# Cross-attention and expert FFN: expert matrices loaded ahead of the keys, one scale for the first, its split on TensorE and ScalarE, low parts shared out anew

## The chip, the cores and the metric

The kernel runs on one core of one Trainium2 chip. The metric is the device time of one execution in microseconds. Of three runs of the kernel before, the median was 1182.24 us (1181.6 to 1185.63).

## The reference, cut to what matters

Sixteen batches of 256 tokens, 256 features, float32. `x` goes through one causal cross-attention over `ctx` and then through a product-key expert layer with 8 heads, 64 keys per half and 4096 experts.

```python
x = x + xattn(layernorm(x), ctx, ctx, w_q, w_k, w_v)       # causal, one head of 256
xn = rmsnorm(layernorm(x)) * norm_w
q = (xn @ ffn_wq.T).reshape(b, t, 8, 2, 128)
sim1, sim2 = q[..., 0, :] . keys[:, :, 0], q[..., 1, :] . keys[:, :, 1]
s1, i1 = top_k(sim1, 8); s2, i2 = top_k(sim2, 8)           # 64 keys each
fs, pk = top_k(all 64 sums, 8)                              # expert index fi = i1 * 64 + i2
hidden = gelu(xn . expert_down[fi]) * relu(fs)
x = x + sum over picks of hidden * expert_up[fi]
```

## The kernel before

The kernel does not gather. It computes the product with all 4096 experts densely: a matrix of weights (tokens by experts, from one-hot products of the picks) is multiplied into the gelu of `z @ down`, and the result goes into `@ up`. The 4096 experts are 32 blocks of 128 (`NE`), taken as 16 pairs (`NPAIR`). Every fp32 operand of a large product is split into a float16 high part and a float16 low part.

Work is software-pipelined over passes `it` of 16 slots `k`. In a pass of the middle, four batches are in flight: the *front* of batch `it` (attention, layer norm, similarities, search for the 8 best keys per half), the *pick* stage of batch `it - 1` (sums of keys, picks, one-hot blocks, the picked weights `s_all`), the *dense* stage of batch `it - 2` (pair `k`: product with down, gelu, times weight, high part, low part, product with up, each some slots behind), and the *tail* of batch `it - 3`. Pass 0 has a front alone and the preparation of the weights, pass 1 adds the picks, pass 2 is the first dense one, and passes 16 to 18 drain. The order on each engine is written out by hand, slot by slot, with semaphores between the engines; each engine runs its list in order.

For a pair `n` in the dense stage: TensorE fills one of three banks `h_ps` with 12 matmuls (L1073); ScalarE applies gelu to its two halves (L441); VectorE multiplies by the weights (L848, `times_weight`); ScalarE copies the float16 high part `w_hi` (L424); then the low part, two slots behind the pair (`LOW_LAG`). In even slots TensorE subtracts the high part in the bank with `minus16` (L1079) and ScalarE copies the rest to `w_lo` (L431); in odd slots VectorE subtracts and writes it (L856). The product with up (L1054, L1056) comes three slots behind. TensorE may fill a bank again only when the low part of three pairs before is made (`low_part_done`).

The front uses layer norm twice: `normalise` on VectorE (`x_normalise` in slot 10 for the next batch, and for x1 in slot 7), after a Newton iteration for the inverse root (L698 to L700).

Preparation of the weights, in passes 0 and 1: the DMA queue of SyncE loads the attention weights, x and context of batch 0, `wv`, the norm row, the keys, `ffn_wq`, x of batch 1, then `expert_down` in four chunks and `expert_up` in four. The keys are turned (slot 3), multiplied with `ffn_wq` (slot 5, L1001), copied (L522), their largest value found (L596), and split into `keys_q` (L525, L609). `expert_down` has one scale per row of a block: VectorE reduces (L617), ScalarE scales 32 tiles in place (L562, `scale_down`), TensorE turns them (L1015, `turn_down`), ScalarE copies high parts with the norm's scale (L570), VectorE makes low parts (L674), from slot 10 of pass 0 to slot 4 of pass 1. `expert_up` gets one scale (`expert_scales`) and is split in pass 1 from slot 5 (`UP_FROM`), two pairs a slot: TensorE multiplies with a scaled identity (L1026), ScalarE copies (L549), TensorE subtracts (L1030), ScalarE copies (L553).

## Time and profile before

| | |
|---|---|
| median of three runs | 1182.24 us |
| profiled execution | 1181.84 us, span 1180.0 us |
| granted TensorE clock, mean over the span | 0.981 |
| TensorE matmul busy | 1103.4 us (94%) |
| VectorE busy | 1049.6 us (89%) |
| ScalarE busy | 778.3 us (66%) |
| GpSimd busy | 3.6 us |
| moved by DMA in the first fortieth of the span | 329 GB/s |

Busy times overlap between engines. A matmul's duration includes its pipeline, so several overlap and the sum of the means is larger than the time held; the starts in a timeline tell what one costs. The same holds for VectorE and ScalarE, where an instruction starts a little before the one ahead of it is reported as ended. The granted clock is a share of 2.4 GHz.

### The profile page before, as it was taken

How to read it: one execution, taken by the hardware profiler on the slowest of the kernel's cores; microseconds unless marked ns; L12 is line 12 of the kernel's file. 1: busy time of each engine (PE TensorE's matmuls, PEld its weight loads, DVE VectorE, ACT ScalarE, POOL GpSimd, SP SyncE). 2: the span in 40 equal slices, each digit the busy share in tenths (PEclk: the TensorE clock that was granted, in tenths of full speed). 3: DMA queues.
4: the chain of work that ended last, by engine and by line, in shares of the span. 5: the costliest groups of instructions: out<-in, count | busy, mean ns of one | idle time of the engine just before them, and what ended most of it. 6: DMA issues, size and time to landing. Idle time of an engine off the chain costs nothing.

```text
span 1180.0 us, 38601 instructions
## 1 busy us (share of the span) xinstructions
PE 1103.4 (94%) x15866; PEld 899.4 (76%) x15866; DVE 1049.6 (89%) x4001; ACT 778.3 (66%) x1545; POOL 3.6 (0%) x19
## 2 busy tenths in 40 slices
PE   4456989999999999999999999999999999998998
PEld 3434577888888787878888887878888887876887
DVE  1698999999999999999999999999999999999833
ACT  1273867766676767677667767677667767675754
POOL 0000000000000000000000000000000000000000
PEclk9868999999999999999999999999999999999999
DMA  9300000000000000000000000000000000000000
GB/s 329 121 1 19 3 19 3 20 12 11 20 2 29 2 28 3 20 12 19 12 2 29 3 29 3 29 3 20 11 3 28 3 19 3 10 3 10 3 11 10
DMA packets 18464, 26.98 MB, mean 23 GB/s; under 512 B 1008, under 2 KB 17264, under 8 KB 17264
## 3 DMA queue, kind: packets, MB, share of 16 engines
q1 hardware_dynamic: 18288, 24.51, 6.1%
q8 instruction: 125, 2.05, 0.7%
q14 instruction: 51, 0.42, 0.1%
HBM read 20.32 MB, written 4.19 MB: 21 GB/s over the span
## 4 chain that ended last, share of the span: by engine, by line
PE 71%; DVE 17%; ACT 7%; issue 5%; POOL 0%; DVEq 0%; POOLq 0%; ACTq 0%
PE bank L1073 23%; PE bank L1054 15%; PE bank L1105 8%; PE bank L1056 7%; PE bank L1188 6%; DVE top_at L733 2%; PE bank L1172 2%; PE bank L1145 2%; DVE hot_a L827 2%; PE bank L1079 2%; DVE bank L848 2%; PE bank L1152 2%; PE bank L1126 2%; DVE hot_j L759 1%; ACT L503 1%
## 5 line engine op out<-in xcount | busy, mean ns | idle before, releaser
L1073 PE MATMUL bank<-z,down_t 128*128 128x256 f16 x3072 | 379.3, 273 | 5.5 <-ACT w_lo L431 4.5
L1054 PE MATMUL bank<-up,w_hi 128*128 128x256 f16 x2048 | 349.5, 273 | 6.3 <-DVEq L878 5.9
L1073 PEld LDWEIGHTS bank<-z,down_t 128*128 128x128 f16 x3072 | 293.6, 98 | 61.1 <-ACT w_lo L431 12.8
L441 ACT ACTIVATE bank<-bank,gelu_scale 128x256 f32<-128x256 f32 x512 | 208.2, 444 | 188.7 <-PE bank L1073 181.3
L1056 PE MATMUL bank<-up,w_lo 128*128 128x256 f16 x1024 | 279.4, 273 | 0.0
L1054 PEld LDWEIGHTS bank<-up,w_hi 128*128 128x128 f16 x2048 | 198.9, 98 | 48.1 <-issue 11.6
L480 ACT ACTIVATE s_all<-bank,s_scale 128x512 f32<-128x512 f32 x256 | 162.2, 686 | 69.6 <-PE bank L1105 69.6
L848 DVE TENSOR_TENSOR bank<-bank,s_all 128x512 f32<-128x512 f32 x256 | 177.6, 694 | 15.5 <-ACT bank L441 10.2
L424 ACT ACTIVATE w_hi<-bank 128x512 f16<-128x512 f32 x256 | 154.6, 604 | 39.8 <-DVE bank L848 39.5
L827 DVE TENSOR_TENSOR hot_a<-codes_t,col 128x2048 f16<-128x2048 f16 x128 | 155.5, 1215 | 3.2 <-PE bank L1105 2.0
L1105 PEld LDWEIGHTS bank<-hot_b,hot_a 64*128 64x128 f16 x8192 | 110.8, 93 | 29.6 <-issue 27.5
L1105 PE MATMUL bank<-hot_b,hot_a 64*128 64x32 f16 x8192 | 123.5, 173 | 1.6 <-ACT s_all L480 1.6
L856 DVE TENSOR_TENSOR w_lo<-bank,w_hi 128x512 f16<-128x512 f32 x128 | 87.4, 683 | 41.4 <-ACT w_hi L424 41.3
L1188 PE MATMUL bank<-keys_q,z 128*128 128x512 f16 x384 | 95.0, 385 | 21.2 <-DVE z L931 21.2
L1056 PEld LDWEIGHTS bank<-up,w_lo 128*128 128x128 f16 x1024 | 100.3, 98 | 11.6
L733 DVE FIND_INDEX8 top_at<-top,sims 128x8 uint16<-128x64 f32 x512 | 100.2, 222 | 0.0
L836 DVE TENSOR_TENSOR hot_b<-hot_j,weights_t 128x1024 f16<-128x1024 f16 x128 | 88.6, 692 | 4.4
L431 ACT ACTIVATE w_lo<-bank 128x512 f16<-128x512 f32 x128 | 76.5, 598 | 0.5 <-PE bank L1079 0.5
L1188 PEld LDWEIGHTS bank<-keys_q,z 128*128 128x128 f16 x384 | 32.8, 99 | 55.6 <-issue 23.3
L735 DVE MAX8 top<-sims 128x8 f32<-128x64 f32 x512 | 67.8, 212 | 0.3 <-ACT sims L418 0.3
L831 DVE TENSOR_TENSOR hot_j<-codes_t,col 128x512 f16<-128x512 f16 x128 | 53.6, 419 | 0.0
L759 DVE FIND_INDEX8 hot_j<-best,hot_a 128x8 uint16<-128x64 f32 x256 | 50.1, 223 | 0.0
(132 smaller groups left out, 1068.5 us busy)
## 6 DMA issues: line engine op xcount, KB each, us to landing
x_in<-in_x SPq DMA_DIRECT2D x16, 256.0 KB, 2.8
q_t<-in_ctx SPq DMA_DIRECT2D x16, 256.0 KB, 2.9
s_all<-in_L_ffn_expert_down SPq DMA_DIRECT2D x4, 1024.0 KB, 11.7
s_all<-in_L_ffn_expert_up SPq DMA_DIRECT2D x4, 1024.0 KB, 19.8
out_dram<-x SPq DMA_DIRECT2D x16, 256.0 KB, 2.2
up<-in_L_ffn_w_q SPq DMA_DIRECT2D x1, 2048.0 KB, 14.2
up<-in_L_ffn_keys SPq DMA_DIRECT2D x2, 256.0 KB, 7.5
up<-in_L_xattn_w_q SPq DMA_DIRECT2D x1, 256.0 KB, 2.7
```

What stands on the lines that cost most here:

```text
L424: nc.scalar.activation(w_hi[:, n % WBUF].rearrange("p e t -> p (e t)"), h_ps[n % HBUF][:], ACT.Copy).then_inc(w_hi_ready, 1)
L441: g = nc.scalar.activation(tile, tile, ACT.Gelu, scale=gelu_scale[:, 2 * k + e : 2 * k + e + 1])
L480: s = nc.scalar.activation(tiles[:, t, :, g * GT : (g + 1) * GT], s_ps[t][:].rearrange("p (n j) -> p j n", n=GT), ACT.Copy, scale=s_scale[ ...
L733: steps.add(nc.vector.max_index(top_at[:, s, t, h, :], top[:, s, t, h, :], sims[:, t, c : c + NKEY]))
L827: hot.add(nc.vector.tensor_tensor(hot_a[:, g % 2].rearrange("p t (c e) -> p t c e", e=2), every(0, P), pairs(col[:]).unsqueeze(1).to_broad ...
L836: nc.vector.tensor_tensor(hot_b[:, g % 2], hot_j[:].unsqueeze(2).to_broadcast(runs), weights_t[:, cols].unsqueeze(3).to_broadcast([P, GT, ...
L848: nc.vector.tensor_tensor(tile, tile, s_all[:, of % 2, 2 * j : 2 * j + 2, :].rearrange("p e t -> p (e t)"), ALU.mult).then_inc(w_ready, 1)
L1054: mm(acc[t], w_hi[:, (n - UP_LAG) % WBUF, e, cols], up[:, 2 * j + e, part, :], start=(j == 0 and e == 0 and t == 0 and part == 0), stop=Fa ...
L1056: u = mm(acc[t], w_lo[:, (n - UP_LAG) % WBUF, e, cols], up[:, 2 * j + e, 0, :], start=False, stop=last, skip_group_check=True)
L1073: h = mm(h_ps[n % HBUF][:, e * NTOK : (e + 1) * NTOK], down_t[:, gp, a, j * P : (j + 1) * P], z16[:, (it + 1) % 3, zp, a, :], start=(e == ...
L1105: m = mm(s_ps[t][:, i * NE : (i + 1) * NE], hot_a[rows, g % 2, i, :], hot_b[rows, g % 2, i, part, :], start=(part == 0), stop=(part == 1))
L1188: m = mm(f_ps[c][:, :], z16[:, b % 3, zp, a, t * P : (t + 1) * P], keys_q[:, kp, a, c * BANK : (c + 1) * BANK], start=(j == 0), stop=(j == ...
```

## The change

- Loading: the norm row comes before everything but the attention weights and batch 0; the four chunks of `expert_down` follow at once, then `wv`, x of batch 1, the keys, `ffn_wq` (with a semaphore of its own) and `expert_up`.
- `expert_down`: GpSimd multiplies it by the norm row as it lands. It has one scale (largest value over all, one reduction across partitions), put into a scaled identity `ident_down`; `gelu_scale` is one number. TensorE turns with `ident_down`, subtracts the high part in the bank; ScalarE copies both parts. `scale_down`, `norm_scales` and VectorE's `low_down` go. The eight groups of two are in slots 8 (two), 11 (two) and 13 (four) of pass 0.
- `expert_up`: split from slot 2 of pass 1; `ident_up` is made by GpSimd; its scales in slot 13 of pass 0.
- Dense stage: TensorE and ScalarE make the low parts in the slots 6, 12, 13, 14 and 15 of each pass, VectorE in the other eleven. One gelu instruction per pair.
- Layer norm: ScalarE normalises, `Identity(x * rstd + offset)`; VectorE computes `offset = -mean * rstd`. For x1 this is in slot 8, for the next batch in slot 10; in pass 0 the scaled copy of z follows in slot 7.

```diff
-    UP_FROM = 5
+    UP_FROM = 2
-    LOW_DOWN = {(0, 13): 0, (0, 14): 1, (0, 15): 2, (1, 0): 3, (1, 1): 4, (1, 2): 5, (1, 3): 6, (1, 4): 7}
+    DOWN_AT = {8: (0, 2), 11: (2, 4), 13: (4, 8)}
+    LOW_LEFT = (6, 12, 13, 14, 15)
...
+            weight(norm_row, norm_w.partition_broadcast(P), norm_loaded)
+            for i in range(NCHUNK):
+                expert_piece(down_in, expert_down, down_loaded, i)
             weight(wv[:], halves(attn_wv), wv_loaded)
-            weight(norm_row, norm_w.partition_broadcast(P), norm_loaded)
+            load_x(1)
...
-            weight(ffn_wq_in, ffn_wq.rearrange("(g p) d -> p g d", p=P), keys_loaded)
-            load_x(1)
+            weight(ffn_wq_in, ffn_wq.rearrange("(g p) d -> p g d", p=P), wq_loaded)
...
+            pool.wait_ge(norm_loaded, 16)
+            for i in range(NCHUNK):
+                pool.wait_ge(down_loaded[i], 16)
+                nc.gpsimd.tensor_tensor(
+                    down_in[:, chunk(i)], down_in[:, chunk(i)],
+                    norm_row.unsqueeze(1).to_broadcast([P, NE // NCHUNK, D]), ALU.mult).then_inc(down_normed, 1)
...
+            def normalise(lane, src, ready):
+                for t in range(NT):
+                    c = lane + t
+                    nc.scalar.activation(normed[:, t, :], src(t), ACT.Identity, bias=offset[:, c : c + 1],
+                                         scale=rstd[:, c : c + 1]).then_inc(ready, 1)
+            def x_normalise(b):
+                act.wait_ge(roots_ready, b + 1)
+                act.wait_ge(x_loaded[b % 2], 16 * (b // 2 + 1))
+                after(act, front_filled, (b - 1) * FILLS + 8)
+                normalise(NT, lambda t: x_in[:, b % 2, t, :], normed_ready)
...
-                        for e in range(2):
-                            tile = h_ps[n % HBUF][:, e * NTOK : (e + 1) * NTOK]
-                            g = nc.scalar.activation(tile, tile, ACT.Gelu,
-                                                     scale=gelu_scale[:, 2 * k + e : 2 * k + e + 1])
-                        g.then_inc(gelu_ready, 1)
-                    if lagged(stages, k, LOW_LAG) and n % 2 == 0:
+                        tile = h_ps[n % HBUF][:]
+                        nc.scalar.activation(tile, tile, ACT.Gelu, scale=gelu_scale[:, 0:1]).then_inc(gelu_ready, 1)
+                    if lagged(stages, k, LOW_LAG) and k in LOW_LEFT:
                         low_part(n - LOW_LAG)
+                    if "front" in stages and k == (8 if it else 7):
+                        act.wait_ge(roots_ready, it + 2)
+                        normalise(0, lambda t: x1[:, it % 3, t, :], z_ready)
...
+                    if "following" in stages and k == 10:
+                        x_normalise(it + 1)
...
+                    if it == 0 and k in DOWN_AT:
+                        for q in range(*DOWN_AT[k]):
+                            high_down(2 * q)
+                            high_down(2 * q + 1)
+                            if q == 0:
+                                act.wait_ge(key_scale_ready, 1)
+                                nc.scalar.activation(keys_q[:, 0], keys_raw, ACT.Copy,
+                                                     scale=key_scale).then_inc(keys_hi_ready, 1)
+                            low_down(2 * q)
+                            low_down(2 * q + 1)
...
             def keys():
-                down_largest(0)
                 dve.wait_ge(keys_raw_ready, 2 * ND)
...
-                down_largest(1)
-                down_largest(2)
+                down_scales()
...
-                down_largest(3)
-                down_scales()
+                up_largest(0)
...
-                up_largest(0)
-                up_largest(1)
...
+            def offsets(lanes, steps):
+                steps.link(nc.vector.scalar_tensor_tensor(offset[:, lanes], mean_var[:, lanes, 0], -1.0, rstd[:, lanes],
+                                                          ALU.mult, ALU.mult))
+                dve.sem_inc(roots_ready, 1)
...
-                    if lagged(stages, k, LOW_LAG) and k % 2:
+                    if lagged(stages, k, LOW_LAG) and k not in LOW_LEFT:
                         low_part((it - 2) * NPAIR + k - LOW_LAG)
...
                         if it == 0 and k == 9:
+                            up_largest(1)
                             up_largest(2)
                             up_largest(3)
...
+                    if it == 0 and k in (1, 3):
+                        down_largest(k - 1)
+                        down_largest(k)
+                    if it == 0 and k == 13:
+                        up_scales()
...
+            def less_down(g):
+                pe.wait_ge(down_hi_ready, g + 1)
+                q, a = g // ND, g % ND
+                mm(down_bank(g)[:], minus16[:], down_t[:, 0, a, q * BANK : (q + 1) * BANK], start=False, stop=True,
+                   skip_group_check=True).then_inc(down_left, 1)
...
+                    if it == 0 and k in DOWN_AT:
+                        for q in range(*DOWN_AT[k]):
+                            turn_down(2 * q)
+                            turn_down(2 * q + 1)
+                            less_down(2 * q)
+                            less_down(2 * q + 1)
```

## Rows read from the trace of the kernel before

**Rows 1.** busy time by stretch: length, each engine's busy us (instructions), PEclk, DMA share, GB/s
```profile
80.00:90.00 10.00, 5.46 (x24) 4.84 (x24) 9.39 (x55) 9.83 (x21) 0.00 (x0) 0.52 0.00 1
364.50:430.30 65.80, 65.42 (x981) 53.98 (x980) 62.86 (x246) 45.92 (x92) 0.00 (x0) 1.00 0.05 14
```

**Rows 2.** the chain that ended last, one inner pass: start us, us, what
```profile
562.70 0.22 PE bank L1091 x4
...
566.90 0.22 PE bank L1079
...
611.64 1.73 PE bank L1145 x8
...
628.53 0.22 PE bank L1091 x4
```

**Rows 3.** timeline of TensorE, setup and slot 5 of an inner pass [idle before]
```profile
37.39 7.25 PE L1001 MATMUL bank<-up 128*128 128x64 f32 x64
...
66.30 6.95 PE L1188 MATMUL bank<-keys_q,z 128*128 128x512 f16 x24 [21.21 <-DVE z L931]
...
86.41 1.94 PE L1015 MATMUL bank<-ident,s_all 128*128 128x128 f32 x8 [2.73 <-ACT s_all L562]
...
109.06 0.61 PE L1091 MATMUL bank<-ident,hot_a 128*128 128x128 f16 x4 [5.65 <-DVEq L817]
...
627.05 1.48 PE L1073 MATMUL bank<-z,down_t 128*128 128x256 f16 x12 [0.36 <-ACT w_lo L431]
```

**Rows 4.** timeline of VectorE in the same inner pass
```profile
562.07 0.69 DVE L856 TENSOR_TENSOR w_lo<-bank,w_hi 128x512 f16<-128x512 f32 x1 [0.67 <-ACT w_hi L424]
562.67 0.69 DVE L848 TENSOR_TENSOR bank<-bank,s_all 128x512 f32<-128x512 f32 x1
563.59 0.70 DVE L848 TENSOR_TENSOR bank<-bank,s_all 128x512 f32<-128x512 f32 x1 [0.23 <-ACT bank L441]
...
573.14 0.16 DVE L700 SCALAR_TENSOR_TENSOR rstd<-newton,rstd 128x4 f32<-128x4 f32 x1
573.34 0.74 DVE L581 TENSOR_SCALAR normed<-x,mean_var,rstd 128x256 f32<-128x256 f32 x2
573.99 0.69 DVE L848 TENSOR_TENSOR bank<-bank,s_all 128x512 f32<-128x512 f32 x1
```

**Rows 5.** groups of instructions: shapes, count | busy us, mean ns | idle before
```profile
L441 ACT ACTIVATE bank<-bank,gelu_scale 128x256 f32<-128x256 f32 x512 | 208.2, 444 | 188.7 <-PE bank L1073 181.3
...
L503 ACT ACT_TABLE_LOAD x14 | 18.0, 1283 | 0.8 <-DVE neg_max L892 0.6
...
L1026 PE MATMUL bank<-s_all,w_hi 128*128 128x512 f32 x32 | 15.9, 626 | 0.7 <-ACT up L553 0.7
...
L570 ACT ACTIVATE down_t<-bank,w_lo 128x512 f16<-128x512 f32 x16 | 10.1, 693 | 0.2 <-PE bank L1015 0.2
```

**Rows 6.** timeline of ScalarE in the setup
```profile
44.68 2.42 ACT L522 ACTIVATE sims<-bank,w_lo 128x512 f32<-128x512 f32 x4 [8.74 <-PE bank L1001]
...
98.23 2.42 ACT L570 ACTIVATE down_t<-bank,w_lo 128x512 f16<-128x512 f32 x4
```

**Rows 7.** transfers by line: count, KB each, median us from issue to landing
```profile
up<-in_L_ffn_w_q SPq DMA_DIRECT2D x1, 2048.0 KB, 14.2
```

**Rows 8.** timeline of GpSimd in the setup
```profile
12.68 0.29 POOL L399 TENSOR_SCALAR_AFFINE_SELECT causal<-causal 128x128 bf16<-128x128 bf16 x1
```

**Rows 9.** timeline of VectorE, setup to pass 2
```profile
47.72 2.28 DVE L596 TENSOR_REDUCE w_lo<-sims 128x1 f32<-128x2048 f32 x1
...
58.81 2.35 DVE L609 SCALAR_TENSOR_TENSOR keys_q<-sims,w_lo,keys_q 128x2048 f16<-128x2048 f32 x1 [0.16 <-DVE w_lo L581]
61.08 4.47 DVE L646 TENSOR_REDUCE w_lo<-s_all 128x1 f32<-128x2048 f32 x2
...
71.87 2.12 DVE L735 MAX8 top<-sims 128x8 f32<-128x64 f32 x16 [0.25 <-ACT sims L418]
...
112.44 0.88 DVE L907 SCALAR_TENSOR_TENSOR x<-bank,inv_sum,x_in 128x256 f32<-128x256 f32 x2 [1.86 <-PE bank L1172]
...
150.16 1.23 DVE L745 TENSOR_TENSOR hot_a<-top 128x1024 f32<-128x1024 f32 x1
...
167.10 0.69 DVE L856 TENSOR_TENSOR w_lo<-bank,w_hi 128x512 f16<-128x512 f32 x1 [0.49 <-ACT w_hi L424]
```

More of the change, by code:

```diff
@@ L123, in cross_attention_and_expert_ffn @@
         newton = sb("newton", [P, 2 * NT])
+        offset = sb("offset", [P, 2 * NT])
         neg_max = sb("neg_max", [P, NT])
@@ L186, in down_bank @@
         def down_bank(g):
[L187 removed]
+            return bank[(g + 4) % TURNED]
         attn_loaded = sem("attn_loaded")
@@ L231, in cross_attention_and_expert_ffn @@
         front_filled = sem("front_filled")
+        roots_ready = sem("roots_ready")
         normed_ready = sem("normed_ready")
@@ L316, in lagged, with low_left, lows @@
             return "dense" in stages if k >= lag else "tail" in stages
+        def low_left(n):
+            return (n + LOW_LAG) % NPAIR in LOW_LEFT
+        def lows(n, left):
+            whole, rest = (n + LOW_LAG + 1) // NPAIR, (n + LOW_LAG + 1) % NPAIR
+            made = whole * len(LOW_LEFT) + sum(1 for k in LOW_LEFT if k < rest)
+            return made if left else n + 1 - made
         def flat(t):
@@ L523, in body @@
                                                          ACT.Copy, scale=norm_col[:, a : a + 1]).then_inc(keys_raw_ready, 1)
-                            act.wait_ge(key_scale_ready, 1)
-                            nc.scalar.activation(keys_q[:, 0], keys_raw, ACT.Copy,
-                                                 scale=key_scale).then_inc(keys_hi_ready, 1)
-                        if it == 0 and k == 10:
-                            for q in range(2):
-                                scale_down(q)
                         if 10 <= k < 14:
@@ L554, in body, with down_cols, high_down, low_down @@
                                                  ACT.Copy).then_inc(up_lo_ready, 1)
[L556 to L571 removed]
+            def down_cols(g):
+                return g % ND, slice(g // ND * BANK, (g // ND + 1) * BANK)
+            def high_down(g):
+                act.wait_ge(down_turned, g + 1)
+                a, cols = down_cols(g)
+                nc.scalar.activation(down_t[:, 0, a, cols], down_bank(g)[:], ACT.Copy).then_inc(down_hi_ready, 1)
+            def low_down(g):
+                act.wait_ge(down_left, g + 1)
+                a, cols = down_cols(g)
+                nc.scalar.activation(down_t[:, 1, a, cols], down_bank(g)[:], ACT.Copy).then_inc(down_lo_ready, 1)
+            x_normalise(0)
             passes(act, body)
@@ L668, in low_down @@
[L668 to L676 removed]
+                    st.link(nc.vector.tensor_reduce(up_max, up_parts, X, ALU.max))
@@ L920, in body @@
                             inverse_root(slice(0, 2 * NT if "following" in stages else NT), front)
-                            normalise(0, lambda t: x1[:, it % 3, t, :], z_ready)
+                            offsets(slice(0, 2 * NT if "following" in stages else NT), front)
                         if it == 0 and k == 7:
-                            norm_scales()
                             keys()
@@ L957, in _ @@
             inverse_root(slice(NT, 2 * NT), front)
-            x_normalise(0)
+            offsets(slice(NT, 2 * NT), front)
             passes(dve, body)
@@ L1038, in low_part_done @@
             def low_part_done(n):
-                pe.wait_ge(w_lo_odd if n % 2 else w_lo_even, n // 2 + 1)
+                pe.wait_ge(w_lo_left if low_left(n) else w_lo_taken, lows(n, low_left(n)))
             def product_with_up(it, k):
@@ L1076, in body @@
                         h.then_inc(h_filled, 1)
-                    if lagged(stages, k, LOW_LAG) and n % 2 == 0:
+                    if lagged(stages, k, LOW_LAG) and k in LOW_LEFT:
                         pe.wait_ge(w_hi_ready, n - LOW_LAG + 1)
@@ L1190, in front @@
                     fill(m)
-                    if b == 0 and i == 3:
-                        for q in range(6):
-                            turn_down(q)
-                if b == 1 and k < 2:
-                    turn_down(6 + k)
             passes(pe, body, experts)
```

185 lines of the change are left out of this document (71 added, 114 removed).

## Prediction

> **What bounds the kernel now.** I read the busy table by stretches first, then the chain of waits through one inner pass, then the timelines of TensorE and VectorE through the same pass and through the setup. The stretches [rows 1] show a repeating pass with TensorE busy for 65.4 of 65.8 us and VectorE for 62.9; ScalarE is at 45.9 and GpSimd at nothing. The chain [rows 2] gives the length of a pass: the transposes of the picks (L1091) come at 562.70 and at 628.53, so one pass is 65.83 us, and there are 13 such steps from pass 2 to pass 15. TensorE's own timeline [rows 3] has one wait in the pass, 0.36 us at slot 5, for ScalarE's low part. In the setup it has three long holes: 21.2 us before the first similarity product (66.30), 5.65 us before the transposes of the picks (109.06), and waits between the turns of the first expert matrix (2.73 before 86.41). VectorE [rows 4] is the close second: in the pass from 560 it waits 0.67 us for `w_hi` and 0.23 us for a gelu, 0.90 us in all, and nothing else is left, because the rest of its gaps are its own dependent steps. The bound is therefore TensorE in the passes with VectorE 0.90 us behind, and in the first 110 us a serial path through VectorE and ScalarE.
>
> **Passes, TensorE.** `LOW_LEFT` has five slots where eight stood, so three products with `minus16` go. One of 512 columns holds the chain for 0.22 us (566.90 in [rows 2]). 3 x 0.22 = 0.66 us, and the 0.36 us wait at slot 5 goes too, since the low part awaited there (slot 2's) moves to VectorE: TensorE alone would need 65.83 - 0.66 - 0.36 = 64.81 us.
>
> **Passes, VectorE.** It takes three more low parts: a low part starts at 562.07 and its follower at 562.67, so 0.60 each, 1.80 us [rows 4]. It loses four normalisations: two occupy 573.34 to 573.99, 0.65, so 1.30 us for four. It gains one dependent step for `offset`, 0.20 us by the steps at 573.14 and 573.34. Net +0.70. Its work without waits is 65.83 - 0.90 + 0.70 = 65.63 us. This is more than TensorE's 64.81, so VectorE becomes the bound and most of TensorE's gain turns into waits for it; I expect them at the picks, since the extra low parts of slots 0, 2 and 4 stand ahead of `encode`. A pass should last about 65.6: 0.25 us less, 3.3 us over 13 (I take the value a little under the sum since the wait at 563.59 is shortened by the merged gelu as well). Bounds: 64.81, 13.3 us over 13, if VectorE's small gaps absorb the added work; 66.3, 6 us lost, if both engines wait for each other in turn.
>
> **Passes, ScalarE.** A gelu pair holds it for 0.81 us (two of 444 ns, overlapped); one of 512 columns is bounded by 0.69, the duration of the plain copy L570, and 0.81, so about 0.1 us less per slot [rows 5]. Three low copies less, about 1.5 us; two pairs of normalisations more, 0.81 each by the gelu's row, also with a scale from a tile. ScalarE is idle for 20 of 66 us, so this costs nothing by itself. Behind the normalisation of slot 8, which waits for `roots_ready`, stand the high part and the copy of the first picked block; that high part waited for VectorE anyway. Without that cover each normalisation would cost 0.81.
>
> **Setup until the picks of pass 1.** The key copies start at 44.68 [rows 6]; I expect this unchanged if three things arrive in time. First, `ffn_wq` now queues behind the 4.2 MB of the first expert matrix: it was issued as the eighth transfer at about 4.8 and landed 14.2 later, at 19.0 us [rows 7]; 4.2 MB at the first slice's 329 GB/s are 12.7 more, 31.7, and it is needed at 37.39 [rows 3]. Second, GpSimd multiplies 4 x 2048 elements by the norm row. No row shows that operation. Its slowest comparable row is 0.29 us for 128 columns [rows 8]: charged per element this is 4.7 us for 2048, four from 13.1 end at 31.9; the lower bound is a VectorE reduction of the same width, 2.28 [rows 9], ending at 22.2. I take 4.7, as that row is GpSimd's own: VectorE then reduces the last quarter by 36.5, ahead of x1, which it forms when TensorE passes on to L1001, at 37.4. The Trainium skill, GPSIMD Engine Reference, section 3.1 Elementwise, gives 4497 ns for a two-input operation on 2048 fp32 and keeps such work on VectorE as its rule; with it the four end at 31.1. Third, `normed` comes from ScalarE before TensorE has turned the context, a few tenths of slack.
>
> VectorE from its key reduction (47.72) [rows 9]: it is free at once now and starts 0.5 earlier; two expert reductions ahead of the key scale go (2.2 each, 4.4, by the pair at 61.08); the scales of the expert matrix come in front (about six small steps, +1.3); from the key scale to the keys' low part the reduction and row scales give way to two copies on ScalarE (-1.1); two reductions ahead of z's low part go (4.4). The first similarity product moves from 66.30 to 57.0-57.2. Three reductions of the second matrix follow (6.9), so the search starts at 64.0 and not 71.87, and ends, with its second half and the up scales, at 76.3.
>
> ScalarE and TensorE from 62.5 work six groups of the first matrix, each two turns, two high copies, two subtractions, two low copies. Four copies are 2.4 us (98.23, [rows 6]) per group if TensorE keeps its upper clock (2.4 GHz); from 80 to 90 it was busy 5.5 of 10 us and granted 0.52, the lower level of 1.2 GHz [rows 1], and there two turns (86.41) take 1.94; with two subtractions of 0.44 and the hand-overs that is 3.1. I take 2.6: 67.7 after two groups, 70.4 after two similarity products, 80.8 after four more. Pass 1's front up to the scores is two turns of 0.9, three copies of 0.6, the product of 1.73 [rows 2] and scores of about 1.4, with hand-overs 6.9 us: 87.3 (80.4 + 6.9, the first turn beginning ahead of the last low copy). VectorE's work up to the picks fits beside what follows: TensorE now does six pairs of the second matrix in slots 2 to 4, each 1.0 (32 instructions, 15.9 us, 16 pairs) plus 0.22, 7.3 in all, with the value product and the probabilities about 2.4: it reaches the picks' transposes at 97.0. Before: 109.06. That is 12.0 us.
>
> From there, the product behind the transposes runs at the upper clock (-1.3), so slot 6 on VectorE starts at 99.1 and not at 112.44. Up to pass 2 it took 37.7 us; two pairs of normalisations less and `offset` are -1.1 and a shorter wait for TensorE, which has ten pairs left instead of sixteen, -0.5: 14.9 us ahead at pass 2. There two low parts come in before slot 5 (+1.2) and a 0.5 us wait goes (167.10, [rows 9]): 14.2. Bounds of this term: 9 (lower clock everywhere, 3.1 per group) and 20 (2.4 per group, up pairs hidden).
>
> **End.** Pass 17 has no front and is TensorE's: -0.66; the drain of pass 15 into 16 is VectorE's, with three low parts more and two less, +0.6. Together 0.
>
> **Sum.** 14.2 + 3.3 + 0 = 17.5. The profiled execution took 1181.84 (span 1180.0), so 1164.3; the median of the runs is 0.4 higher, 1182.24, hence 1165.
>
> **Rivals.**
> *Passes stay TensorE's.* For it: it had only one wait in a pass, and three products are gone. Against it: VectorE's 0.90 us of slack and 0.70 more work. Passes of 64.8 give 13.3 for 3.3: 1155.
> *Passes get longer by coupling.* Extra low parts at slots 0, 2, 4 delay the picks by about 0.7 us before ScalarE's codes and the one-hot blocks. For it: VectorE had only 0.90 us spare. Against: TensorE did not wait for the picks in that pass, and VectorE does other work for 3 us before it needs the codes. At +0.4 us a pass: 1181.84 - 14.2 + 5.2 = 1173.
> *The setup gives little.* The turn groups alternate in lockstep at the lower clock and the up pairs stand in front of the picks: 9 or less for 14.2: 1169; with GpSimd above 5.5 us per quarter ((37.4 - 2.3 - 13.1)/4), x1 is delayed by four times the excess, and at 7 us that is 6 us more: 1175.
> *Table loads (slower).* If Identity were not in gelu's table set, each of the two normalisation places per pass would need a load of 1.28 us there and one back [rows 5]: 5.1 us per pass, of which 13 passes exposed cost 67, for 1231; it decides from 17.5/13 = 1.35 us exposed per pass. Against: Copy stands between Exp and Gelu everywhere without a load of its own; 14 loads stand at the Exp line, one a pass. The Trainium skill, ScalarE: Activation LUTs, section Table sets, says identity is in every set; by that nothing is added.
> *The edits cancel.* All of the 17.5 would be gone with GpSimd at 9.9 us a quarter: 1182.
>
> **How the numbers follow.** Forecast, 1159 to 1170 as its own range: 0.52. TensorE-bound passes: 0.14. Coupling: 0.14. Little from the setup: 0.10. Cancel: 0.05. Table loads or a coupling above 1.35 us per pass: 0.05. The range 1154 to 1176 takes in both bounds of the passes and most of the third rival. About 0.3% (3.5 us) is what a measurement here can tell from no change: faster than 1178.7 is 0.88, within 0.07, slower 0.05.
>
> **What would show it.** First similarity product near 57; picks' transposes of pass 1 near 97; the step between such transposes 65.6 with TensorE waiting 0.5 to 0.8 us for VectorE in it and VectorE waiting under 0.3; GpSimd's multiplications ending by 35 us; no more than 30 table loads. Wrong if the passes' length moves by more than 0.5 us either way, or if x1's step in the setup is later than 40 us.

## The result, and the profile after

The changed kernel takes 1165.57 us (median of 4 runs, 1164.66 to 1166.70); the kernel before, run beside it, 1181.92 (4 runs, 1176.11 to 1185.63). The ratio is 0.988, with a 95% interval of 0.985 to 0.991. The profiled execution after took 1165.47 (span 1163.7), the one of before 1181.84 (span 1180.0), so 16.3 us are to be found.

Three times mark where they lie: the transposes of the picks in pass 2, the same in pass 15, and the end of the span. This table is worked out from TensorE's timeline in each profile.

| | picks of pass 1 | picks of pass 2 | one pass (13 of them) | pass 15 to the end | span |
|---|---|---|---|---|---|
| before | 109.06 | 167.57 | 65.83 | 156.7 | 1180.0 |
| after | 95.19 | 152.91 | 65.96 | 153.3 | 1163.7 |
| forecast of the difference | -12.1 | -14.2 | -0.25 | 0 | -17.5 |
| measured | -13.9 | -14.7 | +0.13 | -3.4 | -16.3 |

The total is near the forecast, and so is the setup. The passes got longer by 1.7 us over 13 where 3.3 less was forecast, and the end gave 3.4 us where nothing was forecast: a miss of 5.0 and one of 3.4 the other way, which largely cancel. That the total is only 1.2 us off is in that part luck.

The busy table by stretches of after, for one pass (it answers to [rows 1]; columns as there):

```profile
80.00:90.00 10.00, 7.98 (x39) 5.81 (x38) 9.12 (x54) 4.67 (x11) 0.00 (x0) 1.00 0.12 28
350.70:416.70 66.00, 64.80 (x976) 53.69 (x976) 63.41 (x246) 43.72 (x77) 0.00 (x0) 1.00 0.05 14
```

TensorE does 0.6 us less per pass and VectorE 0.55 more, yet the pass is no shorter. At 80 to 90 us TensorE is now at its upper clock of 2.4 GHz (granted 1.00) where it was granted 0.52. TensorE's timeline through an inner pass (it answers to [rows 2, 3]):

```profile
542.76 0.38 PE L1070 MATMUL bank<-up,w_hi 128*128 128x256 f16 x2 [0.62 <-DVEq L887]
...
548.62 0.40 PE L1109 MATMUL bank<-ident,hot_a 128*128 128x128 f16 x4
...
561.07 0.66 PE L1150 MATMUL bank<-ident,normed 128*128 128x128 f32 x4 [0.42 <-ACT normed L454]
...
614.59 0.40 PE L1109 MATMUL bank<-ident,hot_a 128*128 128x128 f16 x4
```

Its wait for ScalarE's low part is gone. In its place it waits 0.62 us at 542.76 until VectorE has added the finished sums into x (the semaphore behind L884), and 0.42 us for the normalised tile that now comes from ScalarE. VectorE in the same pass (it answers to [rows 4]):

```profile
548.72 0.69 DVE L865 TENSOR_TENSOR w_lo<-bank,w_hi 128x512 f16<-128x512 f32 x1 [0.21 <-DVE hot_a L825]
...
559.47 0.16 DVE L714 SCALAR_TENSOR_TENSOR rstd<-newton,rstd 128x4 f32<-128x4 f32 x1
559.67 0.16 DVE L718 SCALAR_TENSOR_TENSOR offset<-mean_var,rstd 128x4 f32<-128x4 f32 x1
560.05 0.69 DVE L865 TENSOR_TENSOR w_lo<-bank,w_hi 128x512 f16<-128x512 f32 x1 [0.21 <-DVE offset L718]
560.65 0.69 DVE L857 TENSOR_TENSOR bank<-bank,s_all 128x512 f32<-128x512 f32 x1
```

VectorE waits for no other engine any more. What is left in brackets is 0.21 us, three times a pass, in which a low part stands behind VectorE's own last small step: after `hot_a`, after `offset` and after `top_at`. The `offset` step therefore occupies the engine from 559.67 to 560.05, 0.38 us, though it lasts 0.16.

The setup, first TensorE, then VectorE, ScalarE and GpSimd:

```profile
20.20 1.09 PE L1150 MATMUL bank<-ident,q_t 128*128 128x128 f32 x4 [8.97 <-issue]
...
34.93 7.25 PE L1010 MATMUL bank<-up 128*128 128x64 f32 x64
...
47.96 3.78 PE L1023 MATMUL bank<-w_hi,s_all 128*128 128x128 f32 x16 [1.18 <-DVE w_hi L621]
...
57.40 2.75 PE L1212 MATMUL bank<-keys_q,z 128*128 128x512 f16 x12 [0.74 <-DVE z L939]
...
68.30 1.95 PE L1023 MATMUL bank<-w_hi,s_all 128*128 128x128 f32 x16
70.09 0.38 PE L1031 MATMUL bank<-down_t,minus 128*128 128x512 f16 x1
70.94 0.39 PE L1031 MATMUL bank<-down_t,minus 128*128 128x512 f16 x1 [0.47 <-ACT down_t L604]
71.17 1.95 PE L1023 MATMUL bank<-w_hi,s_all 128*128 128x128 f32 x16
...
95.19 0.39 PE L1109 MATMUL bank<-ident,hot_a 128*128 128x128 f16 x4
```

```profile
44.67 2.29 DVE L635 TENSOR_REDUCE w_lo<-sims 128x1 f32<-128x2048 f32 x1 [3.59 <-ACT sims L567]
...
54.30 2.35 DVE L646 SCALAR_TENSOR_TENSOR keys_q<-sims,w_lo,keys_q 128x2048 f16<-128x2048 f32 x1 [3.22 <-ACT keys_q L581]
...
64.28 2.12 DVE L744 MAX8 top<-sims 128x8 f32<-128x64 f32 x16 [0.26 <-DVE w_lo L677]
```

```profile
42.22 2.42 ACT L567 ACTIVATE sims<-bank,w_lo 128x512 f32<-128x512 f32 x4 [8.74 <-PE bank L1010]
44.52 1.10 ACT L454 ACTIVATE normed<-x,offset,rstd 128x256 f32<-128x256 f32 x2
...
51.78 0.60 ACT L604 ACTIVATE down_t<-bank 128x512 f16<-128x512 f32 x1 [1.11 <-PE bank L1023]
52.27 1.99 ACT L581 ACTIVATE keys_q<-sims,w_lo 128x2048 f16<-128x2048 f32 x1
```

```profile
11.95 17.91 POOL L426 TENSOR_TENSOR s_all<-s_all,w_hi 128x2048 f32<-128x2048 f32 x4 [8.14 <-DMA s_all<-in_L_ffn_expert_down]
```

The first similarity product stands at 57.40 where it was at 66.30 [rows 3], the search at 64.28 where it was at 71.87 [rows 9]. GpSimd's four multiplications take 17.91 us and end at 29.86. The bracket at 20.20 is a new hole: the front stands behind a wait for `wv`, whose transfer now queues behind the first expert matrix (the DMA rows have it landing 14.1 us after its issue at 6.00; the profile names no releaser, and `e5_front_early` below shows that it is this one).

The groups of instructions that answer to [rows 5]:

```profile
L1070 PE MATMUL bank<-up,w_hi 128*128 128x256 f16 x2048 | 349.1, 273 | 11.8 <-DVEq L887 11.5
L483 ACT ACTIVATE bank<-bank,gelu_scale 128x512 f32<-128x512 f32 x256 | 169.6, 663 | 183.3 <-PE bank L1089 175.7
...
L483 ACT ACT_TABLE_LOAD x15 | 19.2, 1283 | 0.3
L548 ACT ACT_TABLE_LOAD x14 | 18.0, 1283 | 0.5 <-DVE neg_max L901 0.3
L454 ACT ACTIVATE normed<-x,offset,rstd 128x256 f32<-128x256 f32 x32 | 17.5, 594 | 10.0 <-DVEq L720 10.0
```

With one more at the start these are 30 table loads, as many as before.

### The profile page after: what moved, and what is told of

Same layout as the page of the kernel before. It is cut to its first block and busy times, and to the rows that moved or that the text cites. A ratio compares the mean times of both kernels' runs of the same rounds, so it can differ in the third digit from the quotient of the medians.

```text
span 1163.7 us, 38387 instructions
## 1 busy us (share of the span) xinstructions
PE 1099.7 (95%) x15898; PEld 901.5 (77%) x15898; DVE 1045.2 (90%) x3978; ACT 739.0 (64%) x1289; POOL 22.2 (2%) x25
## 5 line engine op out<-in xcount | busy, mean ns | idle before, releaser
L1089 PEld LDWEIGHTS bank<-z,down_t 128*128 128x128 f16 x3072 | 296.9, 98 | 53.1 <-DVE w_lo L865 5.3
L483 ACT ACTIVATE bank<-bank,gelu_scale 128x512 f32<-128x512 f32 x256 | 169.6, 663 | 183.3 <-PE bank L1089 175.7
L857 DVE TENSOR_TENSOR bank<-bank,s_all 128x512 f32<-128x512 f32 x256 | 175.0, 689 | 9.9 <-ACT bank L483 7.8
L865 DVE TENSOR_TENSOR w_lo<-bank,w_hi 128x512 f16<-128x512 f32 x176 | 120.7, 686 | 35.4 <-ACT w_hi L467 25.0
L474 ACT ACTIVATE w_lo<-bank 128x512 f16<-128x512 f32 x80 | 47.1, 589 | 0.0
## 6 DMA issues: line engine op xcount, KB each, us to landing
up<-in_L_ffn_w_q SPq DMA_DIRECT2D x1, 2048.0 KB, 12.7
```

The source lines that it names most:

```text
L483: nc.scalar.activation(tile, tile, ACT.Gelu, scale=gelu_scale[:, 0:1]).then_inc(gelu_ready, 1)
L857: nc.vector.tensor_tensor(tile, tile, s_all[:, of % 2, 2 * j : 2 * j + 2, :].rearrange("p e t -> p (e t)"), ALU.mult).then_inc(w_ready, 1)
L865: nc.vector.tensor_tensor(w_lo[:, n % WBUF].rearrange("p e t -> p (e t)"), h_ps[n % HBUF][:], w_hi[:, n % WBUF].rearrange("p e t -> p (e t)"),
L1089: h = mm(h_ps[n % HBUF][:, e * NTOK : (e + 1) * NTOK], down_t[:, gp, a, j * P : (j + 1) * P], z16[:, (it + 1) % 3, zp, a, :], start=(e == ...
```

## The experiments

They ask four things: is VectorE really the bound of the passes, which of the pass edits is worth what, is the setup's gain what was forecast, and what did the setup leave lying. One table holds the measured times; the columns are those of the table above. Every median is that of four runs but for `e7_norm_vector` (10), and `b_again`, `e9_even_two_gelus` and `e8_gpsimd_twice` (1 each). The ratio is to the kernel before on the same chip.

| run | median us | ratio | picks of pass 2 | one pass | pass 15 to the end |
|---|---|---|---|---|---|
| before again, `b_again` | 1176.29 | | 162.14 | 65.82 | 156.7 |
| `e1_even` | 1162.19 | 0.985 (0.982 to 0.989) | 151.85 | 65.54 | 155.5 |
| `e2_six` | 1163.22 | 0.985 (0.982 to 0.989) | 154.62 | 65.55 | 154.9 |
| `e3_setup_only` | 1166.36 | 0.988 (0.985 to 0.992) | 152.31 | 65.82 | 157.4 |
| `e7_norm_vector` | 1178.64 | 1.000 (0.998 to 1.001) | 152.94 | 66.93 | 154.8 |
| `e9_even_two_gelus` | 1170.83 | | 154.41 | 65.90 | 157.8 |
| `e8_gpsimd_twice` | 1179.84 | | 165.42 | 65.99 | 154.7 |
| `e5_front_early` | 1163.08 | 0.988 (0.983 to 0.992) | 147.31 | 65.99 | 153.3 |
| `e6_seven_front` | 1155.31 | 0.980 (0.976 to 0.984) | 147.86 | 65.15 | 155.7 |
| `e10_even_front` | 1157.82 | 0.981 (0.977 to 0.984) | 150.78 | 65.54 | 155.5 |

**The setup alone (`e3_setup_only`).** From the changed kernel, the three pass edits are taken back: low parts in eight even slots, normalisation on VectorE (as in `e7_norm_vector` below), and two gelus.

```diff
-    LOW_LEFT = (6, 12, 13, 14, 15)
+    LOW_LEFT = (0, 2, 4, 6, 8, 10, 12, 14)
...
-                        nc.scalar.activation(tile, tile, ACT.Gelu, scale=gelu_scale[:, 0:1]).then_inc(gelu_ready, 1)
+                        for e in range(2):
+                            tile = h_ps[n % HBUF][:, e * NTOK : (e + 1) * NTOK]
+                            g = nc.scalar.activation(tile, tile, ACT.Gelu, scale=gelu_scale[:, 0:1])
+                        g.then_inc(gelu_ready, 1)
```

> The changed kernel with everything of the dense passes as before: low parts in the even slots, two gelus per pair, normalisation on VectorE without offsets; only the setup (loads, one scale, split on TensorE and ScalarE, second matrix from slot 2) is the new one. Theory, that the whole gain lies in the setup: passes of 65.83 as before, the transposes of the picks in pass 2 near 153 and not 167.6, end 14 to 15 us before 1181.8, 1167 to 1168. Rival, that the normalisation on ScalarE or the gelu carries part of the setup's gain: pass 2 later than 155, time 1170 or more.

Measured: 1166.36, with the pass back at 65.82 and the picks of pass 2 at 152.31. The setup by itself gives nearly all of the gain; the three pass edits together move the median by 0.8 us (1166.36 to 1165.57). Between the two profiles they cost 0.6 up to pass 2 and 1.8 in 13 passes and give 4.1 at the end. Of these 4.1 only 1.6 lie in the drain behind pass 16 (90.6 to 89.0); the rest lies between passes 15 and 16, where TensorE's clock was at its lower level for 6.8 us in `e3_setup_only` and not at all in the changed kernel.

**Eight low parts on TensorE (`e1_even`) and six (`e2_six`).** Only the slots, and the count that goes with them.

```diff
-    LOW_LEFT = (6, 12, 13, 14, 15)
+    LOW_LEFT = (0, 2, 4, 6, 8, 10, 12, 14)    # e1_even
+    LOW_LEFT = (6, 10, 12, 13, 14, 15)        # e2_six
...
-            whole, rest = (n + LOW_LAG + 1) // NPAIR, (n + LOW_LAG + 1) % NPAIR
-            made = whole * len(LOW_LEFT) + sum(1 for k in LOW_LEFT if k < rest)
-            return made if left else n + 1 - made
+            return sum(1 for m in range(n + 1) if low_left(m) == left)
```

> The changed kernel with the low parts in all eight even slots again (TensorE and ScalarE eight, VectorE eight). Theory, that VectorE bounds the pass of 65.97 us because of its three more low parts: VectorE's work falls by 1.8 us and a little more for three hand-overs, to some 64, TensorE is the bound again at 65.5 (65.83 less the 0.36 wait), 13 passes give 6 us, time 1159 to 1160. Rival, that the passes are held up by the normalisation on ScalarE (TensorE waits 0.42 us for it in slot 8) and not by the low parts: the pass stays at 65.8 to 66.0 and the time at 1163 to 1166.

> The changed kernel with six low parts per pass on TensorE and ScalarE (slot 10 added to 6, 12, 13, 14, 15) and ten on VectorE. Theory of the balance: VectorE falls from 65.97 to 65.3, TensorE needs 64.8 + 0.22 = 65.0, so the pass is 65.3 and the time 1157, below both five and eight. Rival, that VectorE is not the bound: one more product on TensorE makes the pass 0.2 longer, 1168.

Measured: with eight the pass is 65.54, 0.42 shorter than with five, and the end 2.3 longer (0.8 of it behind pass 16); the median is 3.4 us lower than that of the changed kernel. With six the pass is 65.55 where 65.3 was expected, and the time 1163.2 where 1157 was: a miss. The passes account for about half of it. Some 3.3 us lie outside them, where TensorE was granted less than in the changed kernel: the product of the keys starts 1.7 later (36.64 for 34.93, with the granted clock rising at 31.1 and not at 26.6), and the end is 1.6 longer with 6.8 us at the lower level where the changed kernel had none. One low part given back to TensorE freed 0.41 of a pass, not the 0.6 that VectorE lost in work. In its trace TensorE's wait for x is gone, the one for the normalised tile is not. TensorE's lines of `e2_six` and of `e1_even`, 300 to 900 us, nine passes (busy us, mean ns, then its idle time ahead of the line):

```profile
L1148 PE MATMUL bank<-ident,normed 128*128 128x128 f32 x72 | 11.3, 280 | 4.0 <-ACT normed L452 4.0
```

```profile
L1087 PE MATMUL bank<-z,down_t 128*128 128x256 f16 x1754 | 215.9, 273 | 2.1 <-ACT w_lo L472 2.1
L1148 PE MATMUL bank<-ident,normed 128*128 128x128 f32 x72 | 11.3, 280 | 0.6 <-ACT normed L452 0.6
```

With eight, TensorE waits 0.3 us a pass (2.7 over nine) and is the bound again. So five slots are past the balance.

**Normalisation back on VectorE with five slots (`e7_norm_vector`).** If VectorE is the bound, its four normalisations lengthen the pass by their whole duration, less the `offset` step, which goes. The excerpt shows the operation alone; its two calls move from ScalarE's order to VectorE's.

```diff
-                nc.scalar.activation(normed[:, t, :], src(t), ACT.Identity, bias=offset[:, c : c + 1],
-                                     scale=rstd[:, c : c + 1]).then_inc(ready, 1)
+                ts(normed[:, t, :], src(t), mean_var[:, c, 0:1], rstd[:, c : c + 1],
+                   ALU.subtract, ALU.mult).then_inc(ready, 1)
```

> The changed kernel with the layer norm's normalisation on VectorE again, as before the change (no offsets, no wait for ScalarE), and only five low parts per pass on TensorE and ScalarE. Theory, that VectorE's work is the length of the pass: 65.97 plus 1.30 for two pairs of normalisations less 0.38 for the offset step, 66.9, so 13 passes are 12 us longer than in the changed kernel and the time is 1177 to 1178. Rival, that VectorE's record of being always busy is only a picture of its queue and TensorE with ScalarE sets the pass: no more than 66.1, 1167.

Measured: 66.93 a pass where 66.9 was expected, and 1178.64, no faster than the kernel before. TensorE's waits in nine passes of `e7_norm_vector`:

```profile
L1078 PE MATMUL bank<-z,down_t 128*128 128x256 f16 x1726 | 212.3, 273 | 3.6 <-DVE w_lo L852 3.6
...
L1059 PE MATMUL bank<-up,w_hi 128*128 128x256 f16 x1152 | 196.4, 273 | 12.5 <-DVEq L874 12.5
```

TensorE waits 16.1 us over nine passes, all for VectorE, against 9.2 in the changed kernel (5.5 for x, 3.7 for the normalised tile). VectorE as the bound is shown by this run. It also shows that the edits can't be priced one by one: given five slots, the normalisation on ScalarE is worth 13 us; given eight, the next run says nearly nothing.

**Two gelus with eight slots (`e9_even_two_gelus`).** The gelu edit of `e3_setup_only` put into `e1_even`.

> The kernel with eight low parts on TensorE and ScalarE, with two gelus of 256 columns per pair again in place of one of 512. It stands between that kernel (pass 65.54 us) and the one with the setup alone (65.82), which differ in the gelu and in the place of the normalisation. If the merged gelu made the 0.28 us, by an earlier low part at slot 5, the pass is 65.8; if moving the normalisation made it, the pass stays at 65.5. I expect the gelu to be worth 0.1 to 0.15, since it saves 0.15 us ahead of the one wait that TensorE has.

Measured: 65.90 a pass. Against `e1_even` (65.54) the merged gelu is worth 0.36 a pass, 4.7 us over 13, where 0.1 to 0.15 was expected; against `e3_setup_only` (65.82) the normalisation on ScalarE is worth nothing here. Behind pass 16 the merged gelu gives 0.8 us (90.6 to 89.8). The two profiles differ by 9.6 us in all, and the rest can't be given to the gelu: 2.6 us lie ahead of pass 2, and 1.5 between passes 15 and 16, where `e9_even_two_gelus` spent 6.8 us at the lower clock and `e1_even` 3.4. TensorE's line of `e9_even_two_gelus`, nine passes, to be held against that of `e1_even`:

```profile
L1089 PE MATMUL bank<-z,down_t 128*128 128x256 f16 x1744 | 214.7, 273 | 4.2 <-ACT w_lo L472 4.2
```

The wait for ScalarE's low part doubles, 2.1 to 4.2 us, which is 0.23 of the 0.36 a pass: the low part stands behind the gelu in ScalarE's order. I had forecast the merged gelu to be hidden. With five slots I did not try it.

**GpSimd twice as slow (`e8_gpsimd_twice`).** The multiplication by the norm row is done twice, so the output is that of a squared norm weight.

```diff
-                nc.gpsimd.tensor_tensor(
-                    down_in[:, chunk(i)], down_in[:, chunk(i)],
-                    norm_row.unsqueeze(1).to_broadcast([P, NE // NCHUNK, D]), ALU.mult).then_inc(down_normed, 1)
+                for again in range(2):
+                    st.link(nc.gpsimd.tensor_tensor(
+                        down_in[:, chunk(i)], down_in[:, chunk(i)],
+                        norm_row.unsqueeze(1).to_broadcast([P, NE // NCHUNK, D]), ALU.mult))
+                pool.sem_inc(down_normed, 1)
```

> The changed kernel with GpSimd's multiplication by the norm row done twice per quarter (the experts' weights are then scaled by the square of the norm weight, so the output is another). Theory of the threshold: GpSimd ends at 12 + 8 x 4.5 = 48 and not at 29.9; VectorE's reductions of slot 3 then end at 50 and not at 34.1, x1 follows at 50.3 instead of 35.2, and everything behind it is 15 us later: pass 2 near 168, time 1180. Rival, that the setup has slack behind x1 for it: less than 8 us.

Measured: 1179.84 where 1180 was expected; the picks of pass 2 come 12.5 us later than in the changed kernel. GpSimd's last pair and TensorE's wait in that kernel:

```profile
39.15 9.10 POOL L427 TENSOR_TENSOR s_all<-s_all,w_hi 128x2048 f32<-128x2048 f32 x2 [0.18 <-POOL s_all L427]
```

```profile
58.27 1.11 PE L1152 MATMUL bank<-ident,normed 128*128 128x128 f32 x4 [14.14 <-ACT normed L456]
```

The last multiplication ends at 48.25, VectorE's reduction of that quarter stands ahead of x1 in its order, and everything behind follows. So GpSimd's price was the point on which the setup's gain hung, and the rival that cancels the edits at 9.9 us a quarter had the mechanism right: at 9.1 nearly all is gone.

**`wv` ahead of the expert matrix (`e5_front_early`).** It removes the hole at 20.20. The reductions of the last two quarters go behind x1, which would otherwise now wait for them.

```diff
+            weight(wv[:], halves(attn_wv), wv_loaded)
             for i in range(NCHUNK):
                 expert_piece(down_in, expert_down, down_loaded, i)
-            weight(wv[:], halves(attn_wv), wv_loaded)
...
-                    if it == 0 and k in (1, 3):
-                        down_largest(k - 1)
-                        down_largest(k)
+                    if it == 0 and k == 1:
+                        down_largest(0)
+                        down_largest(1)
...
                         if it == 0 and k == 7:
+                            down_largest(2)
+                            down_largest(3)
                             keys()
```

> The changed kernel with wv loaded ahead of the expert matrix, and VectorE's reductions of its third and fourth quarter moved from slot 3 to slot 7 of pass 0. In the changed kernel TensorE stands still from 11.2 to 20.2 us until wv has landed. Theory: the front of batch 0 starts near 12, x1 comes near 28, ffn_wq lands at about 28.6 and sets the product of the keys some 6 us earlier than now; the two reductions then lie partly in front of the key reduction, and all that follows is 4 to 6 us earlier: 1160 to 1162. Rival, that the loads of keys and ffn_wq, pushed back by wv, and the reductions take the gain back: 1164 to 1166.

Measured: TensorE's front starts at 11.81 and not 20.20, the similarity product is at 51.81 and the picks of pass 2 at 147.31, 5.6 us earlier. The median is 2.5 us lower, with runs from 1160.36 to 1170.15. The front of `e5_front_early`:

```profile
11.81 0.66 PE L1152 MATMUL bank<-ident,q_t 128*128 128x128 f32 x4 [0.69 <-ACT wqk L447]
...
27.95 7.25 PE L1012 MATMUL bank<-up 128*128 128x64 f32 x64
...
38.69 1.12 PE L1152 MATMUL bank<-ident,normed 128*128 128x128 f32 x4 [3.48 <-ACT normed L454]
```

**Both together (`e6_seven_front`, `e10_even_front`).** The early front with seven slots or with eight.

```diff
-    LOW_LEFT = (6, 12, 13, 14, 15)
+    LOW_LEFT = (2, 6, 10, 12, 13, 14, 15)     # e6_seven_front
+    LOW_LEFT = (0, 2, 4, 6, 8, 10, 12, 14)    # e10_even_front
```

> The kernel with the early front (wv ahead of the expert matrix, two reductions moved to slot 7), and seven low parts per pass on TensorE and ScalarE, in slots 2, 6, 10 and 12 to 15. By the three kernels measured, one low part less on VectorE shortens its pass by 0.42 (65.96 at five, 65.55 at six), so 65.1 at seven, and TensorE, bound at 65.54 with eight, needs 65.3 with seven. Expected: pass 65.3 to 65.4, pass 2 at 147, the end of the last passes 155 us, time 1153 to 1155. Rival, that at seven the engines wait for each other in turn: pass 65.55 or more, 1157.

> The early front with low parts in all eight even slots. Both parts were measured alone: the early front took 5.6 us from the setup, the eight low parts 0.42 us from each pass and added 2.3 at the end. If they add up, pass 65.54, 1156; if the earlier front is lost again in pass 1, because TensorE or VectorE is full there, 1160.

Measured: 1155.31 with seven (1153 to 1155 expected) and 1157.82 with eight (1156 expected). Seven give the shortest pass, 65.15, and `e6_seven_front` is the fastest kernel of the study: 2.0% under the kernel before and 10 us under the changed one. TensorE in nine of its passes has one wait for another engine left:

```profile
L1150 PE MATMUL bank<-ident,normed 128*128 128x128 f32 x72 | 11.3, 280 | 2.4 <-ACT normed L452 2.4
```

**The kernel before, once more (`b_again`).** Unchanged, to see how far its own setup repeats.

> The kernel before, unchanged, for a second profile. In its first profile GpSimd stood still for 9.6 us ahead of its first iota (from 1.5 to 11.1 us), and TensorE and VectorE waited for its constants until 13.3; in the changed kernel's profile the same gap is 0.3 us and the constants are there at 3.7. If the gap belongs to single executions and not to the kernel, it can be absent here, the front of batch 0 then starts near 12 instead of 20.9, and the execution is some 6 us shorter (one of the four runs took 1176.1). If the gap belongs to this kernel's order of loads, it is here again and the time is 1182.

Measured: 1176.29, 5.5 us less than its first profiled execution, 5.0 of it ahead of the picks of pass 1 (104.10 for 109.06; and 162.14 for 167.57 in pass 2). The last section comes back to it. For the account above it means that the setup's gain is 14.7 us against the first profile of before and 9.2 against the second.

## Why the forecast came out, and where it did not

The time lies inside the forecast's own range, and most of the gain comes from the setup, as forecast. Two of the sum's three terms were mis-sized, in opposite directions, and the third was met by errors of its own that cancel.

- **Passes, VectorE: the step that failed.** The mechanism held: VectorE became the bound, TensorE now waits 1.0 us a pass for what VectorE sets (0.5 to 0.8 forecast), and VectorE waits for no other engine. The size did not: 65.96 and not 65.63, so 13 passes cost 1.7 us where 3.3 was to be gained. A small step was priced by its pitch among others like it, 0.20, but the low part behind `offset` starts only 0.38 after it. Two other low parts, behind `top_at` and `hot_a`, have the same wait of 0.2 each, which the sum took to be zero once VectorE had all its inputs. These three make 0.18 + 0.2 + 0.2 = 0.58, more than the 0.33 missing; what gives the other 0.25 back was not separated (the merged gelu may, as it does with eight slots).
- **Passes, where TensorE waits.** The picks were forecast as the place. The matmuls there come without a wait (548.62; their weight loads wait 0.4 us for VectorE, under products that still run); TensorE stops for the sums of x at 542.76 and for the normalised tile at 561.07. The tile's wait was not foreseen: in the forecast nothing but the high part and the copy of the first picked block stood behind the normalisation on ScalarE.
- **Passes, TensorE alone.** 64.81 was forecast. Busy time is 64.80 in 66.0. With low parts given back the line is 64.81 plus 0.22 for each: 65.25 with seven (65.15 measured), 65.47 with eight (65.54). It is good to about 0.1 and no better, since the measured passes still hold waits of 0.27 and 0.3. VectorE's line is 65.96 less 0.60 for each. They cross between one and two low parts given back, hence six to seven slots; six in the slots tried, at 65.55, missed VectorE's 65.36 by 0.2, and why is open, as VectorE waits for no other engine there.
- **Passes, gelu.** Forecast as hidden and counted as nothing. With eight slots it is worth 0.36 a pass. One merged gelu takes 663 ns, under the 0.69 of the forecast's lower bound.
- **End: the other term that was off.** Forecast as 0 from the work of TensorE (-0.66) and VectorE (+0.6); it is -3.4. Behind pass 16 it is -1.6 (90.6 to 89.0). The merged gelu gives 0.8 of this (`e9_even_two_gelus` to `e1_even`), the move from eight slots to five the other 0.8 (89.8 to 89.0). VectorE's low parts wait there for ScalarE's high parts (32.2 us before, 25.0 after, from pass 16 on), so it is likely that the chain of gelu, multiplication, high part, low part and sum sets the time; the chain itself was not tested. The other -1.75 lies between passes 15 and 16, and there the granted clock differs. The same stretch before, after, and in `e8_gpsimd_twice`, whose dense passes are those of the changed kernel:

```profile
1023.33:1089.38 66.05, 61.18 (x944) 49.16 (x942) 61.47 (x239) 39.98 (x80) 0.00 (x0) 0.97 0.02 6
```

```profile
1010.38:1074.68 64.30, 58.94 (x940) 48.15 (x940) 61.89 (x239) 37.55 (x64) 0.00 (x0) 1.00 0.02 6
```

```profile
1023.35:1089.05 65.70, 60.77 (x940) 49.22 (x940) 63.14 (x241) 37.03 (x63) 0.00 (x0) 0.95 0.02 6
```

Before, TensorE stood idle 3.9 us for the finished sums of x and was then granted 0.50 for 3.4 us. After, the waits there were 2.6 and 2.0 us and the clock stayed at 1.00. In `e8_gpsimd_twice` it fell for 6.8 us, and the same work took 1.4 us longer than after. So up to 1.4 of the 3.4 us may be the clock's and not the edits'; how much of it a repetition would keep is open.

- **Setup: right in total, with its parts off.** 14.7 for 14.2 against the first profile of before, and `e3_setup_only` gives it alone; against `b_again` it is 9.2, the size that the forecast kept for its rival of a small gain. So the agreement rests on which execution of before was profiled. The similarity product (57.40 for 57.0 to 57.2) and the search (64.28 for 64.0) stand where forecast, by two errors that cancel. The key copies came 2.5 us earlier than the 44.68 that was taken as unchanged, since the front began 0.7 earlier and took 14.7 us and not 16.5. These 1.8 us go with the clock, as the last section shows: the two products behind the turns of the context take 1.22 and 2.02 us before and 0.71 and 1.08 after. From the key maximum on, 12.7 us were needed where 9.9 was forecast: ScalarE's scaled copy of the keys (52.27) stands behind the first group's high copies, and these behind a pair of turns of 3.78 us, which TensorE did while granted 0.50.
- **Setup, the turns.** This price was misread. The forecast took two turns from the row at 86.41, 1.94 us at the lower level. That row has 8 instructions, since before the change a turn is a transpose. With the scaled identity it is a full fp32 product, and the same two turns are 16 instructions (row 47.96): 3.78 at the lower level and 1.95 at the upper, where the plain ones took 2.78 for three such pairs (73.08 before, granted 1.00). A group costs 2.86 and not 2.6, although the clock stayed at the upper level from 57 us on: behind the turns each group still ends in 0.47 us of waiting for a high copy. At the lower level the turns alone, at 3.78, pass the 3.1 that the forecast had as its bound for a group.
- **GpSimd.** 4.7 us a quarter was forecast, 17.91 for four is 4.48. It ended at 29.86, in time. The Trainium skill, GPSIMD Engine Reference, section 3.1 Elementwise, has 4497 ns for a two-input addition of that width; the trace agrees, with 4.48 us for a multiplication.
- **Rivals.** Passes that stay TensorE's: no, by the waits of TensorE and by `e7_norm_vector`. Coupling: the passes did get longer, by 0.13 and not 0.4, but by VectorE's own work and small steps, without a wait of VectorE for another engine. Little from the setup: no against the first profile of before, 14.7; against `b_again` the 9.2 is what that rival had. Table loads: no, 30 as before with the normalisation in two places of each pass. The Trainium skill, ScalarE: Activation LUTs, section Table sets, has identity in every set; the trace agrees. What the forecast did not have among its rivals is `wv`: I followed `ffn_wq` past the expert matrix, and not the transfer that TensorE's front waits for first. It hid since the front of before began at the same time, 20.86, for another reason: it waited for GpSimd's constants until 13.3.

## What to carry to other kernels

When work moves between two engines that are within 1 us of each other in a pass, write down each engine's pass as a line in the number of pieces moved, and choose the crossing: here six to seven pieces, while five cost 0.4 us a pass. Price a small dependent step by when the next instruction that waits for it starts (0.38), not by the pitch of a row of them (0.20), and price the drain by itself. A turn with a scaled identity is a product, and here it cost twice the plain one (1.95 us against 0.93 for two, both at the upper clock). Before a few microseconds at the start or the end are given to an edit, compare the granted clock of both stretches. When a large transfer is moved ahead, follow every transfer behind it to the wait that it ends, above all on the engine that starts the chain.

## What the runs showed of the hardware that was not expected

**Two levels of one kernel.** The kernel before took about 1176.3 us in some executions (1176.11, 1176.31, 1176.37, 1176.61) and 1180.7 to 1182.7 in most others; on one chip there were times between these too. Its two profiles show where 4 to 5 us of it lie. The front in the first profile, then in `b_again`:

```profile
23.52 3.78 PE L1145 MATMUL bank<-normed_t,wqk 128*128 128x256 f32 x8 [0.69 <-ACT normed_t L418]
27.99 1.22 PE L1152 MATMUL bank<-ctx_t,q_t 128*128 128x128 f32 x4 [0.69 <-ACT q_t L418]
```

```profile
21.42 1.99 PE L1145 MATMUL bank<-normed_t,wqk 128*128 128x256 f32 x8 [0.74 <-ACT normed_t L418]
24.10 0.71 PE L1152 MATMUL bank<-ctx_t,q_t 128*128 128x128 f32 x4 [0.69 <-ACT q_t L418]
```

The same eight products take 3.78 or 1.99 us, a ratio of 1.9. From the first turn of the front to the key product it is 16.5 us in one and 12.2 in the other; the other 1.2 us is a later start of GpSimd's constants. The table by stretches reads a granted clock of 1.00 for these products in both, but this is no measurement: the clock records of the first profile begin at 31.6 us, those of `b_again` at 18.7 and those of the changed kernel at 26.6, each with 1.00, and ahead of its first record a profile shows 1.00 for want of one. Other profiles have records there. The stretch of the eight products in the first profile of before, where no record exists, and in `e9_even_two_gelus`, where one does:

```profile
23.52:27.30 3.78, 3.78 (x8) 2.52 (x8) 0.00 (x0) 0.00 (x0) 0.00 (x0) 1.00 1.02 427
```

```profile
22.53:26.31 3.78, 3.78 (x8) 2.52 (x8) 0.44 (x1) 0.00 (x0) 3.78 (x2) 0.50 1.12 356
```

At a granted 0.50, the lower of the two levels, the duration is the same 3.78 us. So the first profile had its front at the lower level until about 31.6, and `b_again` at the upper one from 18.7, ahead of its front (19.58). In the changed kernels that product took 3.5 to 3.8 us in every profile. The times of `e5_front_early` (1160 to 1170) and `e6_seven_front` (1152 to 1159) spread too, and the long executions of both have a lower mean granted clock (0.982 against 0.989 to 0.992). As that mean counts a start without records as 1.00, this does not settle it; the fastest run of `e6_seven_front` is one with the slow front.

**A gap on GpSimd.** Ahead of its first iota GpSimd stood idle 9.62 us in the first profile of before and 8.41 in `b_again`, and 0.29 in the changed kernel, without a wait that the profile names. Its constants were ready at 13.1, 11.9 and 3.8. The cause was not settled. It matters, as it decides whether `wv`'s late landing shows: the changed kernel got these 9 us and gave them back to the transfer.
